# Layer 0 of a compressed interaction network: four tiles of shifted products, and squares in 64-row array tiles

## The diff under test

Layer 0 now takes shifts 1 to 16 in four tiles, two VectorE instructions a step in place of three, and the rotated copies start at row 1. Shifts 1 to 15 carry both orders of a pair. The squares (shift 0) are formed by ScalarE from the transposed embeddings, whose upper and lower 64 rows hold different samples, 256 columns. TensorE contracts them with a weight of 64 rows for each half of the rows, into the two PSUM banks that layer 0 now has for its two halves of the columns: the four tiles are contracted in pieces of 256 columns, and the eviction is two instructions. A third accumulation bank is added, which only layer 0 uses.

```diff
-T0 = 5
-SYMMETRIC_TO = 13
+T0 = 4
...
+def banks(layer, s):
+
+    t = {0: s - 2, 1: s - 1, 2: s}[layer]
+    return [1 - t % 2, 2] if layer == 0 else [t % 2]
+
+
+def bank_free(layer, s):
+
+    return max([n + 1 for n, key in enumerate(GROUPS[:GROUP[layer, s]]) if set(banks(*key)) & set(banks(layer, s))],
+               default=0)
...
-    ops = [(0, 2), (2, 2), (4, 1 if layer == 0 else 2)]
+    ops = [(0, 2), (2, 2)] + ([] if layer == 0 else [(4, 2)])
...
-        acc = [pb("acc0", [P, BANK]), pb("acc1", [P, BANK])]
+        acc = [pb(f"acc{n}", [P, BANK]) for n in range(3)]
...
-                             x0_rows(s, SHIFT * j, 0, [[STEP, FIELDS], [STEP, SHIFT], [1, STEP]])
+                             x0_rows(s, 1 + SHIFT * j, 0, [[STEP, FIELDS], [STEP, SHIFT], [1, STEP]])
...
                     dve.wait_ge(scratch_written[s % X0TS], rows_written(s - X0TS))
+                    dve.wait_ge(sq_ready, s - X0TS + 1)
...
+            def squares(s):
+
+                act.wait_ge(x0t_ready, s + 1)
+                nc.scalar.activation(sq[s % X0TS][:, :], x0t[s % X0TS][:, :], ACT.Square).then_inc(sq_ready, 1)
+
             def evacuate(layer, s):
...
-                nc.scalar.activation(xs[layer][:, s % 2, :], acc[GROUP[layer, s] % 2][:, :], ACT.Relu
-                                     ).then_inc(evacuated, 1)
+                width = BANK // len(banks(layer, s))
+                for n, bank in enumerate(banks(layer, s)):
+                    ins = nc.scalar.activation(xs[layer][:, s % 2, n * width:(n + 1) * width], acc[bank][:, 0:width],
+                                               ACT.Relu)
+                ins.then_inc(evacuated, 1)
...
+                if layer == 2 and g == 0 and s + 3 < STEPS:
+                    squares(s + 3)
...
-            def contract(bank, weights, z, first, last):
-                for ab in range(2):
-                    ins = nc.tensor.matmul(acc[bank][HID * ab:HID * ab + HID, :], weights,
-                                           z[:, ab * BANK:(ab + 1) * BANK], start=first, stop=last)
+            def contract(key, weights, z, first, last):
+                width = BANK // len(banks(*key))
+                for n, bank in enumerate(banks(*key)):
+                    for ab in range(2):
+                        ins = nc.tensor.matmul(acc[bank][HID * ab:HID * ab + HID, 0:width], weights,
+                                               z[:, ab * BANK + n * width:ab * BANK + (n + 1) * width],
+                                               start=first, stop=last)
                 return ins
...
+            def square_tile(s):
+
+                pe.wait_ge(sq_ready, s + 1)
+                for hi in range(ROWS_HI):
+                    rows = slice(hi * P // ROWS_HI, (hi + 1) * P // ROWS_HI)
+                    for ab in range(2):
+                        nc.tensor.matmul(acc[banks(0, s)[hi]][HID * ab:HID * ab + HID, 0:RUN],
+                                         w0_sq[rows, ab, :], sq[s % X0TS][rows, :], start=True, stop=False)
...
-                if g == 0 and GROUP[layer, s] >= 2:
-                    pe.wait_ge(evacuated, GROUP[layer, s] - 1)
+                if g == 0 and bank_free(layer, s) > 0:
+                    pe.wait_ge(evacuated, bank_free(layer, s))
+                if layer == 0:
+                    square_tile(s)
```

More of the change, by code:

```diff
@@ L127, with build @@
 TURN = {key: n for n, key in enumerate(top_order())}
-def build(nc, dense_t, ids, row_base, tables, w0a, w0b, w1, w2, w_top1, b_top1, w_top2, b_top2, w_top3, out):
+def build(nc, dense_t, ids, row_base, tables, w0a, w0b, w0d, w1, w2, w_top1, b_top1, w_top2, b_top2, w_top3, out):
     F32, I32 = mybir.dt.float32, mybir.dt.int32
@@ L152, in build @@
         w0_mirror = sb("w0_mirror", [P, T0, HID])
+        w0_sq = sb("w0_sq", [P, DHIGH, HID])
         wk = [sb("w1_sb", [P, HALVES * ROT, HID]), sb("w2_sb", [P, HALVES * ROT, HID])]
@@ L164, in build @@
         x0t = [sb(f"x0t{n}", [P, RUN]) for n in range(X0TS)]
+        sq = [sb(f"sq{n}", [P, RUN]) for n in range(X0TS)]
         quad = sb("quad", [P, STEP])
@@ L186, in build @@
         gathered = [sem(f"gathered{n}") for n in range(EMBS)]
-        x0t_ready = sem("x0t_ready")
+        x0t_ready, sq_ready = sem("x0t_ready"), sem("sq_ready")
         scratch_written = [sem(f"scratch_written{n}") for n in range(X0TS)]
@@ L245, in _ @@
             sp.dma_start(idx[:, 1:STEPS, :], ids[:, GATHERS:STEPS * GATHERS]).then_inc(idx_in, 16)
-            for dst, src in ((w0[:, :, :], w0a), (w0_mirror[:, :, :], w0b), (wk[0][:, :, :], w1),
+            for dst, src in ((w0[:, :, :], w0a), (w0_mirror[:, :, :], w0b), (w0_sq[:, :, :], w0d), (wk[0][:, :, :], w1),
                              (wk[1][:, :, :], w2), (wt1[:, 0, :], w_top1[0:P, :]),
@@ L359, in _ @@
                                     ).then_inc(rows_ready, 1)
-            dve.wait_ge(w_in, 16 * 11)
+            dve.wait_ge(w_in, 16 * 12)
             nc.vector.tensor_tensor(out=w0[:, :, :], in0=w0[:, :, :], in1=w0_mirror[:, :, :],
@@ L436, in y_out @@
                 act.dma_start(out[:, c * BLOCK:(c + 1) * BLOCK], top_y[0:1, :]).then_inc(out_written, 16)
+            squares(0)
             fill(0)
@@ L448, in _ @@
                     load_x_rep(1, 1, 1)
+                if n == 1:
+                    squares(1)
                 if n + 1 < len(UNITS):
@@ L455, in _ @@
                     load_x_rep(1, s + 2, 1)
+                if (layer, s, g) == (1, 1, 0):
+                    squares(2)
+                if layer == 2 and g == 0 and s + 3 < STEPS:
+                    squares(s + 3)
                 if layer == 1 and s > 0:
@@ L483, in _ @@
         def _(pe):
-            def contract(bank, weights, z, first, last):
-                for ab in range(2):
-                    ins = nc.tensor.matmul(acc[bank][HID * ab:HID * ab + HID, :], weights,
-                                           z[:, ab * BANK:(ab + 1) * BANK], start=first, stop=last)
+            def contract(key, weights, z, first, last):
[5 more added lines that the diff above has]
+                                               start=first, stop=last)
                 return ins
             def vec_tiles(layer, s, g, i):
-                bank, n = GROUP[layer, s] % 2, VEC[layer, s, g] + i
+                n = VEC[layer, s, g] + i
                 weights = w0 if layer == 0 else wk[layer - 1]
@@ L497, in vec_tiles @@
                 for j in range(tiles):
-                    ins = contract(bank, weights[:, ROT * g + first + j, :], zv[:, n % RING, j, :],
-                                   g == 0 and first + j == 0,
+                    ins = contract((layer, s), weights[:, ROT * g + first + j, :], zv[:, n % RING, j, :],
+                                   layer > 0 and g == 0 and first + j == 0,
                                    g == (0 if layer == 0 else HALVES - 1) and i == len(ops) - 1 and j == tiles - 1)
                 ins.then_inc(zv_used, 1)
+            def square_tile(s):
[5 more added lines that the diff above has]
+                                         w0_sq[rows, ab, :], sq[s % X0TS][rows, :], start=True, stop=False)
             def pool_tiles(layer, s, g, i):
-                bank, n = GROUP[layer, s] % 2, POOLED[layer, s, g] + i
+                n = POOLED[layer, s, g] + i
                 first, tiles = pool_ops(layer, s, g)[i]
@@ L508, in pool_tiles @@
                 for j in range(tiles):
-                    ins = contract(bank, wk[layer - 1][:, ROT * g + first + j, :], zp[:, n % POOL_RING, j, :],
+                    ins = contract((layer, s), wk[layer - 1][:, ROT * g + first + j, :], zp[:, n % POOL_RING, j, :],
                                    False, False)
@@ L609 @@
     row, tile, shift = np.arange(FIELDS)[:, None, None], np.arange(ROT)[None, None, :], np.arange(SHIFT)[None, :, None]
-    delta = SHIFT * tile + shift
+    delta = 1 + SHIFT * tile + shift
     field = (row + delta) % FIELDS
     W0 = plain("L0_rec_W0")
-    both = (delta > 0) & (delta < SYMMETRIC_TO)
+    both = delta < FIELDS // 2
     arrays = {"dense_t": np.ascontiguousarray(plain("dense_ctx").T)}
@@ L625 @@
     arrays["w0b"] = np.ascontiguousarray(mirror.reshape(P, ROT, HID)[:, :T0, :])
+    squares = np.zeros((ROWS_HI, FIELDS, DHIGH, DHIGH, HID), np.float32)
+    for half in range(DHIGH):
+        squares[:, :, half, half, :] = W0[np.arange(FIELDS), np.arange(FIELDS)]
+    arrays["w0d"] = squares.reshape(P, DHIGH, HID)
     for n in (1, 2):
@@ L639 @@
     out = nc.dram_tensor("out", (1, BATCH), mybir.dt.float32, kind="ExternalOutput").ap()
-    build(nc, aps["dense_t"], aps["ids"], aps["row_base"], aps["tables"], aps["w0a"], aps["w0b"],
+    build(nc, aps["dense_t"], aps["ids"], aps["row_base"], aps["tables"], aps["w0a"], aps["w0b"], aps["w0d"],
           aps["w1"], aps["w2"], aps["w_top1"], aps["b_top1"], aps["w_top2"], aps["b_top2"], aps["w_top3"], out)
```

## The program it belongs to

```python
x0 = embeddings                                   # (2048, 32, 16)
xk = x0
for W in (W0, W1, W2):                            # (32, 32, 64), (32, 64, 64), (32, 64, 64)
    xk = jax.nn.relu(jnp.einsum('bmd,bhd,mhk->bkd', x0, xk, W))
    outs.append(jnp.sum(xk, axis=2))
z = jnp.concatenate(outs, axis=1)
h = jnp.concatenate([z, dense_ctx], axis=1)
h = jnp.maximum(h @ W_top1 + b_top1, 0.0)
h = jnp.maximum(h @ W_top2 + b_top2, 0.0)
y = h @ W_top3
```

## Baseline

| what | value |
|---|---|
| time, median of 3 | 1233.87 us (1233.51 to 1235.52) |
| the profiled execution: its time, its span | 1233.03 us, 1231.2 us |
| TensorE matmul busy | 1168.0 us, 95% |
| VectorE busy | 1116.4 us, 91% |
| GpSimd busy | 950.3 us, 77% |
| ScalarE busy | 257.4 us, 21% |
| chain that ended last | TensorE 82%, VectorE 11%, issue 3%, DMA 2% |
| 120 to 600 us: TensorE, VectorE busy | 477.22 and 460.07 of 480 us |
| TensorE's granted clock, mean | 0.996 of full speed |

### Profiler output for the unedited kernel

The page is one execution under the profiler, slowest core; times in us unless marked ns, Lnnn a source line. Parts: engine busy times, 40 slices in busy tenths (PEclk is TensorE's granted clock), DMA queues, the critical chain, the costliest instruction groups (busy, mean ns, idle before and its releaser), DMA issues.

```text
span 1231.2 us, 15642 instructions
## 1 busy us (share of the span) xinstructions
PE 1168.0 (95%) x6080; PEld 541.3 (44%) x6080; DVE 1116.4 (91%) x568; ACT 257.4 (21%) x401; POOL 950.3 (77%) x644
## 2 busy tenths in 40 slices
PE   0489999999999999999999999999999999999998
PEld 0123254453635445353544535344353544536354
DVE  0499999999999999999999999999999999999893
ACT  0112212212221221222221221222122222222211
POOL 6777888878887888878788887887878788783440
PEclk9899999999999999999999999999999999999999
DMA  4878656667655567755567765556775565676130
GB/s 101 267 255 260 201 162 199 196 228 235 191 186 154 197 216 234 230 174 175 172 200 226 235 215 163 181 175 214 231 234 187 155 192 183 225 234 218 48 69 1
DMA packets 107930, 234.50 MB, mean 190 GB/s; under 512 B 20208, under 2 KB 37760, under 8 KB 107856
## 3 DMA queue, kind: packets, MB, share of 16 engines
q1 hardware_dynamic: 54576, 162.14, 37.3%
q10 hardware_dynamic: 36896, 67.13, 19.1%
q0 software_dynamic: 16384, 4.23, 3.4%
HBM read 157.92 MB, written 8.40 MB: 135 GB/s over the span
## 4 chain that ended last, share of the span: by engine, by line
PE 82%; DVE 11%; issue 3%; DMA 2%; POOL 1%; ACT 1%; SPq 0%; ACTq 0%; DVEq 0%
PE acc L486 72%; DVE zv L338 10%; PE top_ps L550 3%; PE top_ps L532 2%; PE top_ps L524 2%; PE top_ps L540 1%; POOL emb L282 1%; PE top_ps L542 1%; DMA x_rep<-x_sb 1%; DVE x0t L348 1%; PE top_ps L557 1%; DMA rot<-x_rows 1%; DMA emb<-tables,idx 0%; ACT x_ps L387 0%; DMA x_rows<-x0t 0%
## 5 line engine op out<-in xcount | busy, mean ns | idle before, releaser
L338 DVE TENSOR_TENSOR zv<-x_ps,rot 128x2048 f32<-128x2048 f32 (+1 forms) x533 | 1099.1, 2119 | 70.7 <-PE acc L486 46.9
L486 PE MATMUL acc<-zv,w_sb 128*64 128x512 f32 x3296 | 762.3, 597 | 18.1 <-DVE zv L338 17.9
L282 POOL DMA_INDIRECT emb<-tables,idx x512 | 487.6, 952 | 142.2 <-issue 135.0
L296 POOL TENSOR_TENSOR zp<-rot,x_rep 128x1024 f32<-128x1024 f32 (+1 forms) x125 | 461.9, 3695 | 107.3 <-DMA x_rep<-x_sb 83.3
L486 PEld LDWEIGHTS acc<-zv,w_sb 128*64 128x64 f32 x3296 | 288.8, 137 | 420.0 <-issue 287.1
L387 ACT ACTIVATE x_ps<-x_rep 128x1024 f32<-128x1024 f32 x128 | 132.1, 1032 | 523.9 <-DVE zv L338 314.3
L486 PE MATMUL acc<-zp,w_sb 128*64 128x512 f32 x800 | 197.5, 592 | 0.0
L486 PE MATMUL acc<-zv,w 128*64 128x512 f32 x640 | 152.5, 601 | 39.6 <-DVE zv L338 39.6
L407 ACT ACTIVATE x_sb<-acc 128x512 f32<-128x512 f32 x96 | 57.3, 597 | 301.5 <-PE acc L486 301.1
L486 PEld LDWEIGHTS acc<-zp,w_sb 128*64 128x64 f32 x800 | 69.2, 137 | 102.4 <-issue 85.6
L486 PEld LDWEIGHTS acc<-zv,w 128*64 128x64 f32 x640 | 62.0, 139 | 109.6 <-issue 89.7
(11 more groups left out here) (24 smaller groups left out, 103.0 us busy)
## 6 DMA issues: line engine op xcount, KB each, us to landing
rot<-x_rows SPq DMA_DIRECT2D x256, 512.0 KB, 6.6
x_rep<-x_sb ACTq DMA_DIRECT2D x256, 256.0 KB, 4.3
quad<-x_rows SPq DMA_DIRECT2D x32, 512.0 KB
emb<-tables,idx POOLq DMA_INDIRECT x512
x_rows<-x0t SPq DMA_DIRECT2D x128, 64.0 KB
w_sb<-w SPq DMA_DIRECT2D x2, 512.0 KB, 5.6
wt<-w_top SPq DMA_DIRECT2D x1, 512.0 KB, 7.7
wt<-w_top SPq DMA_DIRECT2D x1, 256.0 KB, 6.3
```

The source lines that it names most:

```text
L282: nc.gpsimd.indirect_dma_start(emb[s % EMBS][:, i, :], None, tables, bass.IndirectOffsetOnAxis(ap=idx[:, s, i:i + 1], axis=0)).then_inc(ga ...
L296: nc.gpsimd.tensor_tensor(out=zp[:, n % POOL_RING, 0:tiles, :], in0=rot[s % SETS][:, first:first + tiles, :], in1=bass.AP(x_rep[layer - 1] ...
L338: nc.vector.tensor_tensor(out=zv[:, n % RING, 0:tiles, :], in0=bass.AP(x_ps[unit % 2], 0, [[STEP, P], [0, tiles], [1, STEP]]), in1=rot[s % ...
L486: ins = nc.tensor.matmul(acc[bank][HID * ab:HID * ab + HID, :], weights, z[:, ab * BANK:(ab + 1) * BANK], start=first, stop=last)
```

## Measured

Faster: a run takes 1.0% less time than it did.

| what | before | after |
|---|---|---|
| time, median of four | 1234.15 us (1233.51 to 1235.52) | 1220.95 us (1220.89 to 1222.44) |
| ratio to before, 95% interval | | 0.9896 (0.9881 to 0.9911) |
| the profiled execution: its time, its span | 1233.03, 1231.2 us | 1222.44, 1220.6 us |
| steady period of two steps | 72.58 us | 71.79 us |

The change saves 13.2 us. The period is read from the starts of the first perceptron layer's matmuls, which come once in two steps: 563.61 and 636.19 us before, 558.98 and 630.77 us after. It is the same to 0.02 us in all 13 periods from 200 us to the last full one, so 10.2 us of the gain (1144.25 - 200.71 = 943.54 us before, 1133.34 - 200.00 = 933.34 us after) lie there. The two profiled executions differ by 10.59 us in all, so hardly anything is left between them for the start and the end; the medians differ by 3 us more than the 13 periods.

A forecast was written before the change was run, and what follows sets the result against it. TensorE was taken to bound the steady state, held up by waits for VectorE. From 1233.9 us, 20 us of recovered starvation and 5 us of TensorE work were subtracted, giving about 1209 us, range 1194 to 1225 us.

The forecast's parts named there:

- Faster, by about 25 us: Whole kernel: from 1233.9 us to about 1209 us, 20 us from starvation and 5 us from TensorE; chance of faster 0.90.
- 31.6 us of true starvation, of which 20 us come back: TensorE's accumulation loads, 60 to 1180 us: 60.0 us waiting for VectorE less 97 usual gaps; two thirds of 31.6 us recovered.
- VectorE is relieved by 1.217 us a step, more than the starvation: VectorE, every step: one single-tile product of 1.217 us goes away, 39 us over 32 steps, against 31.6 us of starvation.
- the two engines run nearly level: Steady state: TensorE and VectorE each hold the other up, with waits of 60.0 us for VectorE and 43.4 us for TensorE.
- Squares in 0.43 us if four array tiles run at once, 0.87 us if only column pairs do: TensorE's square tile, eight instructions: 0.43 us saves 12 us in all; 0.87 us loses the kernel 2 us.
- 0.06 us a step for splitting the other four tiles: TensorE, layer 0: cutting the other four tiles into half-width pieces adds 0.06 us a step.
- 5 us from TensorE: TensorE's layer 0 work: 5 us saved, taken as the middle between 12 us saved and 2 us lost.
- Slower, if the squares ran singly and the array drained around them for another 0.3 us, 1252 us: TensorE's square tile: 1.74 us plus 0.3 us of drain, 38 us more against 20 recovered; chance of slower 0.06.

The follow-up runs named there:

- VectorE's part alone: The kernel before without layer 0's third VectorE product; TensorE contracts the fourth tile a second time with the fifth weight: 1224.97 us, ratio 0.9927.

## Looking back

### Why the prediction was right in direction and too large

The main cause of the gain is that layer 0's single-tile product no longer takes one of the three places in the ring, the product buffers that VectorE fills and TensorE empties in turn. The kernel before with a fourth place, and no other edit, took 1225.31 us, 9 us less than before; its period of two steps fell from 72.58 to 71.95 us, and the chain of work that ended last then had TensorE alone in the steady part. That it is the place, and not VectorE's time, was shown by putting the product back into the changed kernel outside the ring: the period stayed at 71.80 us. The rest is TensorE's shorter work: the changed kernel's period is 71.79 us, 0.16 us below that. The two make up the 0.79 us that the period lost, four fifths and one fifth.

- *Faster, by about 25 us.* Right in direction; 13.2 us were measured (1234.15 to 1220.95 us), inside the forecast range of 1194 to 1225 us.
- *31.6 us of true starvation, of which 20 us come back.* This step failed, in its size and in what it rests on: 9 us came back in place of 20. It took the 60.0 us that weight loads waited for VectorE and subtracted a usual gap for each. The same sum over the trace after gives 21.7 us, although VectorE is not on the steady chain there at all. The starvation was 0.63 us a period, one stall in two steps, some 8 us over the 13 steady periods, and all of it came back, not two thirds.
- *VectorE is relieved by 1.217 us a step, more than the starvation.* The product did go away, but its time was not what TensorE lacked. With the product put back into the changed kernel, in a buffer outside the ring, the period stayed at 71.80 us and the kernel took 1223.90 us. With the same product put back inside the ring, in a place that TensorE could not use, it took 1264.85 us. Same load on VectorE, 41 us apart: the lead that the ring allows was short, not VectorE's time. That the two engines run nearly level was true of their busy shares (before, VectorE was busy for 460 of 480 us), but a busy share doesn't say which of the two runs out.
- *Squares in 0.43 us if four array tiles run at once, 0.87 us if only column pairs do.* Neither came, but something between: 0.59 us in the chain with 64-row tiles, 0.86 us with the same squares contracted in 128-row tiles. So the row halves overlap in part. Of these 0.27 us a step only 0.12 us reached the period, since the 56 matmuls behind the squares took 8.75 us instead of 8.60 us. Left out altogether, the squares gave back 0.74 us a step, hardly less than the 0.87 us of the tile that they replace.
- *0.06 us a step for splitting the other four tiles.* This held. With the squares left out, the period was 70.32 us, and the work of before without a stall took 71.95 us, so a step was 0.815 us shorter for a tile of 0.868 us; the split cost about 0.05 us, an estimate from these two runs.
- *5 us from TensorE.* Of the right size by luck: it was the middle of two cases, neither of which came. With VectorE's part alone the kernel took 1224.97 us, so the rest of the change is worth 4.0 us. In the steady part it shows 0.20 us a period, 2.6 us of those.
- *Slower, if the squares ran singly and the array drained around them for another 0.3 us, 1252 us.* This did not come: the squares took 0.59 us, not 1.74 us, and the matmuls behind them 0.15 us more. No row read before the result had a price for such a drain.

What stays open is the 3 us by which the medians differ beyond the steady periods. Single executions of the changed kernel differ by half of that (1220.89 to 1222.44 us), and the two profiled ones differ by 10.59 us in all, 10.2 us of it in the periods. No run isolates the start and the end, beyond that VectorE's product put back outside the ring cost 2.95 us there by the medians. Nor does a run show what the 0.15 us behind the squares consist of.

### What to carry to other kernels

When the engine that writes buffers and the engine that reads them are both nearly fully busy, ask first for how long the reader would run on what lies between them while the writer is held up, and price a small item by the buffer place that it takes, not by its time alone. One more place in the ring is a cheaper test of this than taking work away: here it gave 9 of the 13 us. Size starvation by the chain, or by the period against the sum of the reader's instruction times; here the waits of weight loads counted time in which the array was still at work.

### What the runs showed that was not expected

- A dummy product that took one place in the ring of three in each step made the kernel slower by 44 us against the changed kernel (1264.85 and 1220.95 us), while TensorE did the same work: the period rose by 2.88 us, more than the 2.4 us that the two products themselves take.
- Contracting the squares in 64-row array tiles, with 128-row tiles around them, saved only 0.12 of the 0.27 us that the rows of the squares show (0.59 against 0.86 us), at a granted clock of 1.00, the higher of its two levels, over the steady part.
- The split of a 512-column matmul into two of 256 columns is nearly free: 16 of them took 1.67 us when they followed 128-row squares, 0.104 us each, half of the 0.217 us of 512 columns.
